# Second attention step of a graph network: level flags gathered on TensorE instead of GpSimd, with new orders on GpSimd and SyncE

### What is the reference?

```python
# layer 0: x = layernorm(x + GAT(x, adj)), adjacency softmax over 4096 nodes, 4 heads (unchanged by the diff)
def _top_p_attention(X, W1, W2, W3):
    q = X @ W1.T @ W2.T
    k = X @ W3.T
    logits = q @ k.T / TAU
    probs = jax.nn.softmax(logits, axis=-1)
    idx = jnp.argsort(-probs, axis=-1)
    sp = jnp.take_along_axis(probs, idx, axis=-1)
    cs = jnp.cumsum(sp, axis=-1)
    keep_sorted = cs - sp < TOP_P                     # 0.9
    rows = jnp.arange(probs.shape[0])[:, None]
    mask = jnp.zeros(probs.shape, dtype=bool).at[rows, idx].set(keep_sorted)
    A = probs * mask
    return A / jnp.maximum(A.sum(-1, keepdims=True), 1e-12)
# layer 1, X is 4096 x 256, S the adjacency, STEPS = 2
R = S + jnp.eye(N, dtype=X.dtype)
R = R / R.sum(-1, keepdims=True)
Z = jnp.zeros_like(X)
Xf = X
Xa = X
for n in range(STEPS):
    A = _top_p_attention(Xa, W1, W2, W3)
    Xf = R @ Xf
    Xa = A @ Xa
    Z = Z + Xf @ U1[n].T + Xa @ U2[n].T
h = X + Z
# LayerNorm of h with ln_g, ln_b; then x = layernorm(x + that)
```

### Which lines change?

In the second step (s = 1) VectorE reduces the five flags of each row to one (lev1). TensorE turns this column into one row of PSUM (gather_level) between the two row products of a round, in round 0 after the other work, and VectorE takes the maximum from there; ScalarE counts the PSUM slot as free. GpSimd no longer calls levels in this step, and does the work of the final LayerNorms right after r_post, ahead of scale_a, accumulate and bracket. The final LayerNorms begin one round later. SyncE issues the chunk loads of a round in two groups, with the stores of finished rows (rstore) between them. Step s = 0 is unchanged.

```diff
@@ -47,7 +47,7 @@
     CT = 4
     RLEAD = 0
 
-    fslot = {max(HT + m - RLEAD + 1, 2 * m + 4): m for m in range(HT)}
+    fslot = {max(HT + m - RLEAD + 2, 2 * m + 4): m for m in range(HT)}
     LAST = max(fslot)
 
     def pairs_in(n):
@@ -168,6 +168,7 @@
         iota = r1.take(16)
         lev = r1.take(5)
         levr = r1.take(5)
+        lev1 = r1.take(1)
         levi = r1.take(1).bitcast(I32)
         w8 = r1.take(3, 8)
         zE = r1.take(3)
@@ -386,20 +387,23 @@
                     for i in range(2):
                         ld(gxi[:, i, :], tile_of(gx_d, 2 * p + i), g["gi"])
 
-            def adjpairs(n):
+            def adjpairs(n, half):
                 for p in pairs_in(n):
-                    for q in range(2 * p * NCH, 2 * (p + 1) * NCH):
+                    for q in range((2 * p + half) * NCH, (2 * p + half + 1) * NCH):
                         adjchunk(q + AJR)
 
-            gxload(0)
-            adjpairs(-1)
-            for n in range(LAST + 4):
-                for p in pairs_in(n - 1):
+            def rstore(n):
+                for p in pairs_in(n):
                     for i in range(2):
                         r = 2 * p + i
                         sp.wait_ge(g["yd"], r + 1)
                         ld(tile_of(y_d if r < NT else z_d, r % NT), yr[:, i, :], g["ys"])
                     gxload(p + 1)
+
+            gxload(0)
+            adjpairs(-1, 0)
+            adjpairs(-1, 1)
+            for n in range(LAST + 4):
                 if 3 <= n < NT + 3:
                     sp.wait_ge(g["acc"], n - 2)
                     ld(tile_of(h_d, n - 3), hh, g["nz"])
@@ -426,10 +430,14 @@
                         ld(finz[:, i, :], tile_of(z_d, r), g["fi"])
                         ld(finx[:, r % 4, :], tile_of(X_d, r), g["fi"])
                 if HT in pairs_in(n):
+                    rstore(n - 1)
                     sp.wait_ge(g["ys"], 16 * NT)
                     sp.wait_ge(g["R"], NT * NCH)
                     chunked(xf, y_d)
-                adjpairs(n)
+                adjpairs(n, 0)
+                if HT not in pairs_in(n):
+                    rstore(n - 1)
+                adjpairs(n, 1)
             sp.wait_ge(g["fd"], 16 * NT)
             barrier(sp, kS[1])
 
@@ -563,21 +571,18 @@
                     if s == 1:
                         for p in pairs_in(n - 1):
                             r_post(p)
+                        if n - 2 in fslot:
+                            final_second(fslot[n - 2])
+                        if n - 1 in fslot:
+                            final_first(fslot[n - 1])
+                        if n in fslot:
+                            final_add(fslot[n])
                     if 1 <= n <= NT:
                         scale_a(n - 1)
                     if 2 <= n <= NT + 1:
                         accumulate(n - 2)
-                    if s == 1:
-                        if n - 2 in fslot:
-                            final_second(fslot[n - 2])
-                        if n - 1 in fslot:
-                            final_first(fslot[n - 1])
-                        if n < NT:
-                            levels(n)
-                        if n in fslot:
-                            final_add(fslot[n])
-                        if n + 2 < NT:
-                            bracket(n + 2)
+                    if s == 1 and n + 2 < NT:
+                        bracket(n + 2)
                 barrier(po, kS[s])
 
         @block.tensor
@@ -811,6 +816,10 @@
                                       start=(j == 0), stop=(j == NT - 1))
                         last.then_inc(g["av"], 1)
 
+                def gather_level(t):
+                    pe.wait_ge(g["lv"], t + 1)
+                    mm(lslot()[0:1, 0:128], lev1, ident_s, start=True, stop=True).then_inc(g["pl"], 1)
+
                 for t in range(2):
                     mq(None, t, zx(None, t))
                     if s == 0:
@@ -838,8 +847,11 @@
                     if s == 0 and tx is not None:
                         gx(tx)
                     if s == 1:
+                        if n == 0:
+                            gather_level(0)
                         for p in pairs_in(n):
                             Rmul(2 * p)
+                            gather_level(n)
                             Rmul(2 * p + 1)
                 barrier(pe, kS[s])
 
@@ -1048,6 +1060,9 @@
                                 av_ev(n - 1)
                             if n >= 2 or n + 3 < NT:
                                 mq_ev(n - 2 if n >= 2 else None, n + 3 if n + 3 < NT else None)
+                    if n < NT:
+                        lc[0] += 1
+                        ac.sem_inc(g["el"], 1)
                     for r in items[:1]:
                         r_ev(r)
                     if n + 2 < NT:
@@ -1305,7 +1320,8 @@
                     if s == 0:
                         v.tensor_scalar(lev[:, 3:4], nt_, r_, None, ALU.is_gt).then_inc(g["lv"], 1)
                     else:
-                        v.tensor_scalar(lev[:, 3:4], part, 8.5, None, ALU.is_ge).then_inc(g["lv"], 1)
+                        link(v.tensor_scalar(lev[:, 3:4], part, 8.5, None, ALU.is_ge))
+                        v.tensor_reduce(lev1, lev, AX.X, ALU.max).then_inc(g["lv"], 1)
 
                 def mark(sync, t, j):
                     io = iota[:, 8 * j:8 * j + 8]
@@ -1355,8 +1371,13 @@
                         mark(link, t, 0)
                         if t + 2 < NT:
                             rmax(t + 2)
-                    ve.wait_ge(g["lr"], t + 1)
-                    link(v.tensor_reduce(levi[0:1, :], levr[0:1, :], AX.X, ALU.max))
+                    if s == 0:
+                        ve.wait_ge(g["lr"], t + 1)
+                        flags = levr[0:1, :]
+                    else:
+                        ve.wait_ge(g["pl"], levat[t])
+                        flags = bank(2 * ((levat[t] - 1) % 3))[0:1, 0:128]
+                    link(v.tensor_reduce(levi[0:1, :], flags, AX.X, ALU.max))
                     level = ve.value_load(levi[0:1, :], min_val=0, max_val=2)
                     with ve.If(level >= 1):
                         if s == 0:
@@ -1376,12 +1397,16 @@
                 if s == 1:
                     el_at += 2 + NL // 2
                     eat[1] = el_at
-                for n in range(NT - 1 - s):
-                    el_at += NL // 2 + (NCH if n >= 1 else 0)
-                    eat[n + 1 + s] = el_at
+                levat = {}
+                for n in range(NT):
+                    el_at += NCH if n >= 1 else 0
+                    if n + 1 + s < NT:
+                        el_at += NL // 2
+                        eat[n + 1 + s] = el_at
                     tx = n + 2 + s < NT
                     el_at += 2 if (n >= 2 or tx) else 0
-                    el_at += 1 if (s == 0 and tx) else 0
+                    el_at += 1 if (s == 1 or tx) else 0
+                    levat[n] = el_at
                 if s == 0:
                     cmax(0)
                 else:
```

### Where does the old version spend its time?

The page is one execution under the profiler, slowest core; times in us unless marked ns, Lnnn a source line. Parts: engine busy times, 40 slices in busy tenths (PEclk is TensorE's granted clock), DMA queues, the critical chain, the costliest instruction groups (busy, mean ns, idle before and its releaser), DMA issues.

```text
span 4335.3 us, 66096 instructions
## 1 busy us (share of the span) xinstructions
PE 3723.9 (86%) x25236; PEld 3136.2 (72%) x25236; DVE 3619.4 (83%) x6399; ACT 3108.2 (72%) x3129; POOL 1179.7 (27%) x1476
## 2 busy tenths in 40 slices
PE   8677877777777769999999759999999998889886
PEld 5677777777777747777777548888887877667665
DVE  2999999999999939888888199999999877787775
ACT  3788889898988855555555378888888766776661
POOL 0000000000000000101001145555555565566565
PEclk9899999999999989999999879999999999999888
DMA  3211111111111020000000213322233323322332
GB/s 118 92 47 64 45 59 53 47 64 47 64 46 66 27 71 12 19 16 18 17 16 18 73 45 99 100 93 93 94 107 116 121 79 105 102 89 79 106 98 75
DMA packets 131760, 292.49 MB, mean 67 GB/s; under 512 B 14123, under 2 KB 94187, under 8 KB 127059
## 3 DMA queue, kind: packets, MB, share of 16 engines
q1 hardware_dynamic: 131410, 287.99, 20.1%
HBM read 250.19 MB, written 37.75 MB: 66 GB/s over the span
## 4 chain that ended last, share of the span: by engine, by line
PE 34%; ACT 31%; issue 16%; POOL 14%; DVE 3%; DMA 1%; SPq 0%; ACTq 0%; POOLq 0%; DVEq 0%
PE ps L810 11%; PE ps L653 9%; ACT b L881 7%; ACT b L1000 7%; ACT b L1001 7%; ACT b L875 3%; POOL b L479 3%; PE ps L799 3%; PE ps L755 3%; PE ps L634 2%; POOL b L476 2%; POOL b L482 2%; ACT b L981 2%; ACT b L869 1%; POOL b L543 1%
## 5 line engine op out<-in xcount | busy, mean ns | idle before, releaser
L714 PE MATMUL ps<-b 128*128 128x257 f32 x4096 | 927.6, 387 | 114.2 <-DMA b<-in_adjTb 105.2
L714 PEld LDWEIGHTS ps<-b 128*128 128x128 f32 x4096 | 790.9, 194 | 244.6 <-DMA b<-in_adjTb 110.7
L810 PE MATMUL ps<-b 128*128 128x257 f32 x4096 | 901.2, 379 | 0.0
L653 PE MATMUL ps<-cb,b 128*128 128x128 f32 x4096 | 606.2, 312 | 321.8 <-ACT b L875 321.8
L810 PEld LDWEIGHTS ps<-b 128*128 128x128 f32 x4096 | 770.8, 189 | 111.4
L653 PEld LDWEIGHTS ps<-cb,b 128*128 128x128 f32 x4096 | 546.1, 163 | 371.3 <-ACT b L875 329.5
L1161 DVE SCALAR_TENSOR_TENSOR b<-b 128x4096 f32<-128x4096 f32 x128 | 566.5, 4426 | 61.7 <-ACT b L869 58.2
L1163 DVE CUSTOM_DVE_ANT_0 b<-b 128x4096 f32<-128x4096 f32 x128 | 566.4, 4425 | 5.7 <-DMA b<-in_adj 1.3
L881 ACT ACTIVATE b<-ps 128x1024 f32<-128x1024 f32 x512 | 499.8, 1022 | 73.7 <-PE ps L653 72.6
L634 PE MATMUL ps<-b 128*64 128x128 f32 x8192 | 503.5, 276 | 0.0
L875 ACT ACTIVATE b<-b 128x4096 f32<-128x4096 f32 x128 | 474.4, 3706 | 8.2 <-DVE b L1165 8.2
(11 more groups left out here) (184 smaller groups left out, 4854.0 us busy)
## 6 DMA issues: line engine op xcount, KB each, us to landing
b<-in_adjTb SPq DMA_DIRECT2D x256, 512.0 KB, 3.7
b<-in_adj SPq DMA_DIRECT2D x32, 2048.0 KB, 8.1
y_d<-b SPq DMA_DIRECT2D x64, 128.0 KB, 1.7
h_d<-b SPq DMA_DIRECT2D x64, 128.0 KB, 1.8
b<-h_d SPq DMA_DIRECT2D x64, 128.0 KB, 2.2
b<-in_xT SPq DMA_DIRECT2D x1, 4096.0 KB, 15.5
b<-in_x SPq DMA_DIRECT2D x32, 128.0 KB, 2.2
b<-y_d SPq DMA_DIRECT2D x32, 128.0 KB, 2.0
```

The costliest lines, as they stand in the source:

```text
L653: last = nc.tensor.transpose(bank(2 * (gq % 3), 2)[:, b * 128:(b + 1) * 128], ub[:, u % UB, j * 128:(j + 1) * 128], ident_s)
L714: last = mm(b[:, 0:XA], aj[:, q % AJR, e, :], xf[:, j, :], start=(j == 0), stop=(j == NT - 1))
L810: last = mm(o[:, 0:XA], at[:, q % ATR, b, :], xa[:, j, :], start=(j == 0), stop=(j == NT - 1))
```

### How fast was the old version?

| | |
|---|---|
| median of 3 runs | 4336.78 us (4332.68 to 4336.88) |
| the profiled execution | 4337.12 us, span 4335.3 us |
| TensorE (PE) busy | 3723.9 us (86%) |
| VectorE (DVE) busy | 3619.4 us (83%) |
| ScalarE (ACT) busy | 3108.2 us (72%) |
| GpSimd (POOL) busy | 1179.7 us (27%) |
| mean granted TensorE clock | 0.938 |
| chain that ended last | PE 34%, ACT 31%, issue 16%, POOL 14%, DVE 3% |
| step s = 1 | from about 2440 us to the end |
| second half of it, one round: wait of ScalarE's L999 for GpSimd's L484 | 8.22 us |
| the same round: wait of TensorE's L714 for a chunk of in_adjTb | 9.34 us |

### What was predicted before the run?

GpSimd's chain of waits bounds the second half at 62.0 us a tile, then VectorE at 53.6 to 54 us; 107 us plus about 13 us gives 120 us, so 4217 us, 8 in 10 between 4165 and 4275.

### What happened to the run time?

Faster: a run takes 2.2% less time than it did.

| | before | after |
|---|---|---|
| median | 4335.19 us (4332.68 to 4336.88, 4 runs) | 4238.21 us (4236.52 to 4238.83, 4 runs) |
| ratio | 1 | 0.9776, 95% interval 0.9759 to 0.9793 |
| profiled execution, span | 4335.3 us | 4237.1 us |

The account below looks back on a forecast made before the run.

Parts of the forecast that it names:

- a reduction that blocks it for 14.8 us a round: GpSimd's queue, second half of the second attention step: partition_all_reduce with both gaps, about 14.8 us a tile, not all seen.
- VectorE becomes the bound: Second half of the second attention step, after the reduction's removal: VectorE sets the pace at 53.6 to 54 us a tile.
- the loads that pass the row stores: SyncE's queue: half of the chunk loads, for which TensorE waits, pass the row stores; no separate size given.
- The size of the round: Second half, one row tile: 52.2 us of VectorE plus 1.1 us level read and 0.3 us reduction, 53.6 to 54 us.
- VectorE's time from the mask to the end of rmax: Second half, start of one mask (L1370) to end of rmax (L1196): VectorE needs 52.2 us.
- 13 rounds times 8.2 us: Second half of the second attention step: 13 tiles gain 8.2 us each, 107 us.
- 13 us more from the tail and the first half: Tail and first half of the second attention step together: about 13 us gained beyond the second half's 107 us.
- The prediction's strongest way to a slower kernel: TensorE blocks on the flag before the second row product, VectorE waits: 1.5 us on 32 tiles, 4385 us; slower overall 0.04.

### Why was the prediction right, and where its sum missed?

- **What bounded the second half before, and what the removal is worth.** A round is the time from one of VectorE's masks to the next, one row tile; in the second half of the step (from mask 17 on) the final LayerNorms run beside it. The prediction said that GpSimd's queue, with a reduction that blocks it for 14.8 us a round, holds the second half at 62 us a round, and that without it VectorE becomes the bound, so that only some 8 us a round are won. That held. The round fell from 62.3 to 54.8 us on average over ten rounds, and VectorE ran through these rounds without a gap longer than 1.2 us. With 4.2 us of VectorE's work (the LayerNorms' statistics) left out as well, the round fell further, to 51.2 us, and the kernel to 4198.8 us (one run), so VectorE bounded the changed kernel there.
- **The cause of the gain.** Before, bracket on GpSimd, which sets the starting bounds of the threshold search, waited for everything ahead of it in the queue, and ScalarE, then VectorE, waited for bracket: a loop of 62.6 us (bracket 11.3, ScalarE's levels 19.7, scale_a and accumulate 2.2, LayerNorm work 10.8, the reduction 7.0, the gap behind it and final_add 11.7 us). VectorE's own round is about 54 to 55 us. An edit that takes some 8 us out of that loop gains all there is to gain. The change has two: it takes the reduction out, and it moves the LayerNorm work to a time in which GpSimd waits for ScalarE anyway (7.5 us a round). With the gather alone (the reduction gone, both old orders kept) the kernel took 4233.2 us, with GpSimd's new order alone (the reduction still there) 4244.9 us, with the whole change 4238.2 us, against about 4335 us with neither. Here the prediction was incomplete: it credited the reduction's removal only and gave GpSimd's new order nothing, while either suffices by itself.
- **The chunk loads.** The prediction counted the loads that pass the row stores among what the change brings. They bring nothing: with SyncE's new order alone the kernel took 4338.7 us, ratio 1.0006 (0.9997 to 1.0016). TensorE's 8.5 us a round of waiting for chunks became 9.6 us of waiting for the mask. And with the gather alone, under the old order of loads, those waits fell from 68.3 to 16.2 us in 500 us by themselves; no run isolates why.
- **The size of the round.** Predicted 53.6 to 54 us, measured 54.8. The mis-sized term is VectorE's time from the mask to the end of rmax, taken as 52.2 us from the kernel before: it became 53.3 us (3747.90 to 3801.20). GpSimd's new order is what lengthens it. With it, one 128x1 statement of the search took 378 ns in place of 159 ns on average, and VectorE was busy for 51.5 us a round in place of 50.4; with the gather alone and GpSimd's old order these stayed at 159 ns and 50.4 us, and the round was 54.0 us, as predicted. The gain came out right all the same: 13 rounds times 8.2 us were predicted as 107 us, and the 13 rounds from mask 17 to mask 30 gave 106.4 us. In part that is luck: over these 13 rounds the mean was 62.1 us before and 53.9 us after, as the first two after the change, 51.3 and 52.1 us, were shorter than the 54.8 us of those behind them.
- **The step that failed: 13 us more from the tail and the first half.** They cost 9 us instead. The first half lost 0.45 us a round (50.80 to 51.25 over eleven rounds), in all 3.4 us up to VectorE's mask of tile 15: TensorE is busy for 560 of 560 us there (2750 to 3310 us), before and after, and the gather is 0.38 us of its work. With the reduction put back in place of the gather and the new orders kept, the round of the first half was 50.7 us again. Around mask 16 the flag stands in TensorE's queue behind a row product that itself waits for stored rows; VectorE waited 9.9 us for the gather, and the round from mask 15 to mask 16 took 58.9 us instead of 52.5. The next one took 51.6 us instead of 56.1, so that the net cost of the two is 2.0 us. With the reduction put back they took 52.8 and 55.8 us, as before. The end lost 3.9 us. That the LayerNorms begin one round later does not explain most of it: with the gather alone, where they begin as early as before, the end behind mask 31 took 59.5 us, against 56.9 us before and 60.9 us after; what does is not shown. A cost of 9 us where a gain of 13 us was expected is nearly all of the 21 us between 4217 and 4238 us.
- **The flag behind the row product.** The prediction's strongest way to a slower kernel was TensorE blocked by the flag ahead of its second product, with VectorE waiting for the gather. Both exist. TensorE waits 1.5 us for the flag in the round read, but that costs nothing in the second half, since TensorE waits another 1.8 us for the mask in the same round and is not the bound. VectorE's long wait for the gather, 9.9 us, came at mask 16 alone; elsewhere it was at most 2.4 us.
- **The granted clock** in the second half (3560 to 4060 us) rose from 0.92 to 1.00 as TensorE's idle stretches went. It was not what set the round: with the gather alone it was 0.98 and the round was shorter, 54.0 us.

### What carries over to other kernels?

Where an engine's in-order queue closes a loop with others, add up the loop from the chain of waits (here 62.6 us) and compare it with the busiest engine's own round (54 to 55 us): the difference bounds what an edit of the queue can give, whichever of its pieces is taken out, and here two such edits did not add. A wait of an engine that does not bound the round can move to another line when it is removed, as 8.5 us for chunks did here. Work that is moved within one engine's queue can lengthen the work of another that now runs beside it: here it cost VectorE, the new bound, 1.1 us a round. Before moving an operation to an engine with spare time on average, look at the stage in which that engine has none: a gather of 0.38 us cost its full length on TensorE in the first half.

### What did the runs show of the hardware?

A partition_all_reduce on GpSimd shows 0.39 us of busy time and costs about 14 us of its queue: some 6 us before it and some 7.5 us until the next operation begins, which the profile counts as busy on no engine. In 3560 to 4060 us the means were 6.2 and 7.7 us in the kernel before, and 6.3 and 7.5 us with the reduction put back under the new orders; single ones reach 6.9 and 8.0 us. The Trainium skill, page "GPSIMD Engine Reference", section "Instruction dispatch", says that the first call of a freshly loaded GpSimd kernel pays about 6 us without a visible instruction, 5.95 us measured. The gap ahead of the reduction is of that size, but it stands ahead of every one of the 32 reductions of the step, and no trace shows what fills it.

GpSimd operations on one element per partition (128x1) that begin just behind the start of one of VectorE's long two-input passes are stretched to its end. The timeline after:

```profile
3757.79 4.48 DVE L1264 SCALAR_TENSOR_TENSOR b<-b 128x4096 f32<-128x4096 f32 x1
```

```profile
3757.58 0.34 POOL L489 TENSOR_SCALAR b<-b 128x1 f32<-128x1 f32 x1
3757.89 4.59 POOL L490 TENSOR_SCALAR b<-b 128x1 f32<-128x1 f32 x1
```

L490 begins 0.1 us after VectorE's pass and ends 0.2 us after it; the same statement (L482 there) took 0.34 us in the first bracket of the step in the kernel before, when no such pass ran. In the loop two of bracket's operations were stretched in this way (L476 4.29 us, L479 4.54 us). So bracket took 11 us in the loop and not the 2.9 us from its start to L484's end in that first call. The Trainium skill, page "SBUF — State Buffer", section "Who interferes with whom", states that a VectorE instruction with two SBUF inputs contends with a GpSimd instruction that reads SBUF, as the second input comes through a read interface that the two share; the rows agree, and the pass, which began first, kept its 4.48 us.
